# Latent attention: rotated and absorbed queries in five split passes over 192 rows

## What was changed

The tail of the latents (rows 128 to 191) is put twice into the 128 partitions of one transposed tile; rounded to fp32r in all 128, and then the lower 64 are overwritten with the low part. The tail weights are loaded twice, too, so that one pass with their high part makes high by high and low by high, and a second pass with their low part (zeros in the lower 64 rows) makes high by low. The first 128 rows take three passes. The fp32 copies of the latents that GpSimd kept and the DMA copies of the weights fall away. The weights of a pair are split one pair ahead: the high part on ScalarE before tile 2, the low part on VectorE at tile 3.

```diff
+def latent_queries(pe, g, out, cols):
+    split3(pe, out, (g.wq_s[:, 0, :], g.wq_s[:, 2, :]), (g.qat_h[:, 0, cols], g.qat_l[:, cols]), True, False)
+    pe.matmul(out, g.wq_s[:, 1, :], g.qat_h[:, 1, cols], start=False, stop=False)
+    return pe.matmul(out, g.wq_s[:, 3, :], g.qat_h[:, 1, cols], start=False, stop=True)
+
+def wq_low(v, g, raw, done):
+    v.tensor_tensor(g.wq_s[:, 2, :], raw[:, 0:P], g.wq_s[:, 0, :].bitcast(F32), ALU.subtract).then_inc(done, 1)
+    v.tensor_tensor(g.wq_s[0:QR1, 3, :], raw[0:QR1, P:2 * P], g.wq_s[0:QR1, 1, :].bitcast(F32),
+                    ALU.subtract).then_inc(done, 1)
...
 # projection stage, TensorE
-                    pe.wait_ge(lat_evac, 3 * t + 2)
+                    pe.wait_ge(lat_lo, 3 * t + 2)
...
                     for n in range(2):
-                        pe.matmul(ps_r[:, n, :], qat0[:], g.wr0[:, n * 512:(n + 1) * 512], start=True, stop=False)
-                        mm = pe.matmul(ps_r[:, n, :], qat1[:], g.wr1[:, n * 512:(n + 1) * 512], start=False, stop=True)
+                        cols = slice(n * 512, (n + 1) * 512)
+                        split3(pe, ps_r[:, n, :], (main_h, main_l), (wr_h[:, 0, cols], wr_l[:, 0, cols]), True, False)
+                        pe.matmul(ps_r[:, n, :], tail, wr_h[:, 1, cols], start=False, stop=False)
+                        mm = pe.matmul(ps_r[:, n, :], tail, wr_l[:, 1, cols], start=False, stop=True)
...
-            staged(4, pe, step)
+            unrolled(4, step)
...
 # ScalarE
-                    act.activation(qat0[:], ps_t[:, 0:P], ACT.Copy).then_inc(lat_evac, 1)
-                    act.activation(qat1[:], ps_t[0:QR1, P:2 * P], ACT.Copy).then_inc(lat_evac, 1)
+                    act.activation(g.qat_h[:, :, ds(t * P, P)], ps_t[:, 0:2 * P].rearrange("p (a c) -> p a c", a=2),
+                                   ACT.Copy).then_inc(lat_evac, 1)
...
-                        act.activation(g.wr0, g.wr0, ACT.Copy, scale=g.qnw0[:, 0:1]).then_inc(wr_scaled, 1)
-                        act.activation(g.wr1, g.wr1, ACT.Copy, scale=g.qnw1[:, 0:1]).then_inc(wr_scaled, 1)
+                        act.activation(wr_h[:, 0, :], g.wr0, ACT.Copy, scale=g.qnw0[:, 0:1]).then_inc(wr_hi, 1)
+                        act.activation(wr_h[:, 1, :], g.wr1, ACT.Copy, scale=g.qnw1[:, 0:1]).then_inc(wr_hi, 1)
...
 # VectorE; the first four lines once, in step 2, ahead of the sums for the norm
+                    v.scalar_tensor_tensor(wr_l[:, 0, :], g.wr0, g.qnw0[:, 0:1], wr_h[:, 0, :].bitcast(F32),
+                                           ALU.mult, ALU.subtract).then_inc(wr_lo, 1)
+                    v.scalar_tensor_tensor(wr_l[0:QR1, 1, :], g.wr1[0:QR1, :], g.qnw1[0:QR1, 0:1],
+                                           wr_h[0:QR1, 1, :].bitcast(F32), ALU.mult, ALU.subtract).then_inc(wr_lo, 1)
...
                     v.tensor_tensor(kck[:, 0, :], krc[:], krs[:], ALU.add).then_inc(kr_done, 1)
+                if three:
+                    t = i - 2
+                    v.wait_ge(lat_evac, 2 * t + 2)
+                    v.tensor_tensor(g.qat_l[:, ds(t * P, P)], ps_t[:, 0:P], g.qat_h[:, 0, ds(t * P, P)].bitcast(F32),
+                                    ALU.subtract).then_inc(lat_lo, 1)
+                    tail = g.qat_h[QR1:P, 1, ds(t * P, P)]
+                    v.tensor_tensor(tail, ps_t[QR1:P, P:2 * P], tail.bitcast(F32), ALU.subtract).then_inc(lat_lo, 1)
+                    v.tensor_tensor(g.kt_l[:, :, ds(t * P, P)], ps_t[:, 2 * P:4 * P].rearrange("p (a c) -> p a c", a=2),
+                                    g.kt_h[:, :, ds(t * P, P)].bitcast(F32), ALU.subtract).then_inc(lat_lo, 1)
+                if two:
+                    t = i - 1
                     v.wait_ge(rrms_done, t + 1)
-                    v.tensor_scalar(qa[:], ps_a[:, 0:QL], rrms[:, 0:1], None, ALU.mult).then_inc(latents_done, 1)
+                    v.tensor_scalar(qa[:], ps_a[:, 0:P], rrms[:, 0:1], None, ALU.mult).then_inc(latents_done, 1)
+                    v.tensor_scalar(qtail[:], ps_a[:, P:QL].rearrange("p (o c) -> p o c", o=1).broadcast_to([P, 2, QR1]),
+                                    rrms[:, 0:1], None, ALU.mult).then_inc(latents_done, 1)
                     v.tensor_scalar(kck[:, 1, :], ps_a[:, QL:QL + KL], rrms[:, 1:2], None,
                                     ALU.mult).then_inc(latents_done, 1)
-                if three:
-                    t = i - 2
-                    v.wait_ge(lat_evac, 3 * t + 3)
-                    v.tensor_tensor(g.kt_l[:, :, ds(t * P, P)], ps_t[:, 2 * P:4 * P].rearrange("p (a c) -> p a c", a=2),
-                                    g.kt_h[:, :, ds(t * P, P)].bitcast(F32), ALU.subtract).then_inc(key_lo, 1)
...
 # GpSimd
-                if three:
-                    t = i - 2
-                    pool.wait_ge(lat_evac, 3 * t + 2)
-                    pool.tensor_copy(g.qat0[:, ds(t * P, P)], qat0[:]).then_inc(qat_kept, 1)
-                    pool.tensor_copy(g.qat1[:, ds(t * P, P)], qat1[:]).then_inc(qat_kept, 1)
...
 # heads, TensorE: one half of the queries of the next pair
-                pe.matmul(out, wq0[:], g.qat0[:, cols], start=True, stop=False)
-                pe.matmul(out, wq1[:], g.qat1[:, cols], start=False, stop=True).then_inc(query_done, 1)
+                latent_queries(pe, g, ps_s[:, half, lt.FREE_BANK, :],
+                               slice(half * 512, (half + 1) * 512)).then_inc(query_done, 1)
...
 # heads, ScalarE ahead of tile WEIGHTS_AT = 2
+            def weights_high(n):
+                if not (isinstance(n, int) and n == 1):
+                    act.wait_ge(query_done, 2 * n - 2)
+                act.activation(g.wq_s[:, 0:2, :], g.wq[:, ds(n, 1), :].rearrange("p o (a c) -> p (o a) c", a=2),
+                               ACT.Copy).then_inc(q_hi, 1)
...
 # heads, VectorE
+                    if i == lt.WEIGHTS_AT + 1 and not last:
+                        v.wait_ge(q_hi, 5 * n + 6)
+                        wq_low(v, g, g.wq[:, ds(n + 1, 1), :].squeeze(1), wq_lo)
```

More of the change, by code:

```diff
@@ L26 @@
 WH_N = QL + KL + KL + D
+QD = QL + QR1
+WD_N = WH_N + QR1
 NE, FI = 8, 176
@@ L238, in latent_projections @@
         rrms = b.sb("rrms", [P, 2])
-        qa = b.sb("qa", [P, QL])
+        qa = b.sb("qa", [P, P])
         kck = b.sb("kck", [P, 3, DR])
@@ L242, in latent_projections @@
         krs = b.sb("krs", [P, DR])
-        qat0 = b.sb("qat0", [P, P])
-        qat1 = b.sb("qat1", [QR1, P])
+        qtail = b.sb("qtail", [P, 2, QR1])
+        wr_h = b.sb("wr_h", [P, 2, H * DR], F32R)
+        wr_l = b.sb("wr_l", [P, 2, H * DR], F32R)
         rot = g.u_space[:, 2048:3072].rearrange("p (h c) -> p h c", c=DR)
@@ L253, in latent_projections @@
         ps_q = b.ps("ps_q", [P, 2, 512])
-        wh = b.sb("wh", [P, 2, WH_N])
+        wh = b.sb("wh", [P, 2, WD_N])
         wh_loaded = b.sem("wh_loaded")
@@ L258, in latent_projections @@
         wa_split = b.sem("wa_split")
-        wr_scaled = b.sem("wr_scaled")
+        wr_hi = b.sem("wr_hi")
+        wr_lo = b.sem("wr_lo")
         xt_hi = b.sem("xt_hi")
@@ L271, in latent_projections @@
         lat_evac = b.sem("lat_evac")
-        key_lo = b.sem("key_lo")
-        qat_kept = b.sem("qat_kept")
+        lat_lo = b.sem("lat_lo")
         rope_mm = b.sem("rope_mm")
@@ L287, in load @@
                     sp.wait_ge(w_done, p)
-                sp.dma_start(wh[:], dram["wh"][ds(p, 1)].squeeze(0)).then_inc(wh_loaded, 16)
+                src = dram["wh"][ds(p, 1)].squeeze(0)
+                sp.dma_start(wh[:, :, 0:QL], src[:, :, 0:QL]).then_inc(wh_loaded, 16)
+                sp.dma_start(wh[:, :, QL:WD_N], src[:, :, P:WH_N]).then_inc(wh_loaded, 16)
             load(0, True)
@@ L298, in first_queries @@
             def first_queries():
-                pe.wait_ge(qat_kept, 2 * NT)
+                pe.wait_ge(lat_lo, 3 * NT)
+                pe.wait_ge(wr_lo, 4)
                 pe.wait_ge(w_evac, 3 * NP)
@@ L304, in first_queries @@
                 for half in range(2):
-                    cols = slice(half * 512, (half + 1) * 512)
-                    pe.matmul(g.ps_first[:, half, :], g.wq[:, 0, 0:P], g.qat0[:, cols], start=True, stop=False)
-                    pe.matmul(g.ps_first[:, half, :], g.wq[0:QR1, 0, P:2 * P], g.qat1[:, cols], start=False, stop=True)
+                    latent_queries(pe, g, g.ps_first[:, half, :], slice(half * 512, (half + 1) * 512))
             def step(i, one, two, three, four, least):
@@ L316, in step @@
                     if least >= 2:
-                        pe.wait_ge(latents_done, 2 * t)
+                        pe.wait_ge(latents_done, 3 * t)
                         pe.wait_ge(kr_parts, 2 * t)
@@ L325, in step @@
                     t = i - 2
-                    pe.wait_ge(latents_done, 2 * t + 2)
+                    pe.wait_ge(latents_done, 3 * t + 3)
                     pe.wait_ge(key_copied, t + 1)
                     if least >= 3:
[L329 to L332, removed]
```

(83 more changed lines are left out.)

14 lines of the change are left out of this document (3 added, 11 removed).

## What the kernel has to compute

```python
q = rmsnorm(hidden_states @ Wq_a, q_norm_w) @ Wq_b          # latent of 192, then 16 heads x 192
q_pass, q_rot = (q[..., :D_NOPE], q[..., D_NOPE:])          # 128 and 64
kv = rmsnorm(hidden_states @ Wkv_a, kv_norm_w) @ Wkv_b      # latent of 64
k_pass, v = (kv[..., :D_NOPE], kv[..., D_NOPE:])
q_rot = apply_rope(q_rot, cos, sin)
k_rot = apply_rope(k_rot, cos, sin)
scores = jnp.einsum('bqhd,bkhd->bhqk', qf, kf) * scale      # causal mask, softmax, values, Wo
```

## The kernel as it stood

| | |
|---|---|
| time, median of 3 | 1290.27 us |
| profiled execution, its time | 1287.96 us |
| its span | 1286.2 us |
| granted clock, mean | 0.968 |
| PE busy | 1167.0 us (91%) |
| DVE busy | 786.0 us (61%) |
| ACT busy | 700.7 us (54%) |
| POOL busy | 355.0 us (28%) |
| PE busy, 40 to 60 us (projection stage) | 20.00 us |
| DVE busy there | 15.85 us |
| PE busy, 114.5 to 360 us (heads) | 228.32 of 245.5 us |
| DVE, ACT busy there | 186.56, 176.05 us |

### One profiled run, no edit

One profiled execution on the slowest core, in us unless ns is written; L12 is line 12 of the kernel. 1 busy time (PEld: TensorE's weight loads), 2 busy tenths in 40 slices (PEclk: granted clock), 3 DMA queues, 4 the chain that ended last, 5 costly groups with the idle time before them and its releaser, 6 DMA issues. The chain is left out here.

```text
span 1286.2 us, 22336 instructions
## 1 busy us (share of the span) xinstructions
PE 1167.0 (91%) x7132; PEld 969.7 (75%) x7132; DVE 786.0 (61%) x1872; ACT 700.7 (54%) x1519; POOL 355.0 (28%) x353
## 2 busy tenths in 40 slices
PE   5979999999998889998989998879999987998898
PEld 3537787777777789996879998757777766885687
DVE  3757787777877455654435665577777865336521
ACT  3546776777776245553325554448888875323122
POOL 2653332213300310000000001216767735332122
PEclk9999999999999989998999999989999997998799
DMA  4200000000000500000000000010010200000000
GB/s 159 74 22 4 18 21 19 7 20 17 20 3 16 169 33 0 0 1 1 1 25 1 0 0 3 1 49 18 17 34 17 82 2 27 1 1 11 1 1 33
DMA packets 12877, 29.83 MB, mean 23 GB/s; under 512 B 2448, under 2 KB 7872, under 8 KB 12160
## 3 DMA queue, kind: packets, MB, share of 16 engines
q1 hardware_dynamic: 11568, 27.86, 7.1%
q10 hardware_dynamic: 1232, 0.98, 0.3%
HBM read 23.36 MB, written 1.11 MB: 19 GB/s over the span
## 5 line engine op out<-in xcount | busy, mean ns | idle before, releaser
L941 DVE TENSOR_REDUCE a_negmax<-a_ps_s 128x1 f32<-128x128 f32 (+7 forms) x128 | 95.8, 748 | 51.4 <-PE a_ps_s L797 50.2
L888 ACT ACTIVATE a_pt_h<-h_ps_first 128x512 fp32r<-128x512 f32 (+1 forms) x192 | 86.4, 486 | 57.1 <-PE h_ps_first L806 57.1
L966 DVE TENSOR_TENSOR a_pt_l<-h_ps_first,a_pt_h 128x512 fp32r<-128x512 f32 (+1 forms) x192 | 100.5, 550 | 20.0 <-ACT a_pt_h L888 17.3
L2043 ACT ACTIVATE f_w_l<-c_ps_t 128x512 fp32r<-128x512 f32 x144 | 86.1, 598 | 38.6 <-PE c_ps_t L1974 32.4
L876 ACT ACTIVATE g_space<-a_ps_s,a_negmax 128x128 f32<-128x128 f32 (+7 forms) x128 | 95.1, 743 | 15.8 <-DVE a_negmax L941 13.6
L2173 POOL TENSOR_TENSOR f_w2f_l<-g_space,f_w_l 128x512 fp32r<-128x512 f32 x67 | 85.6, 1289 | 58.3 <-ACT g_space L2050 57.9
L66 PE MATMUL m_ps_b<-m_w_h,m_xt_h 128*128 128x352 f32 (+1 forms) x288 | 99.5, 346 | 2.0 <-DVE m_xt_l L1303 2.0
L806 PE MATMUL h_ps_first<-g_ident,g_space 128*128 128x128 f32 x576 | 85.5, 275 | 15.9 <-DVE a_pt_l L966 15.9
L67 PE MATMUL m_ps_b<-m_w_l,m_xt_h 128*128 128x352 f32 (+1 forms) x288 | 94.8, 329 | 0.0
L68 PE MATMUL m_ps_b<-m_w_h,m_xt_l 128*128 128x352 f32 (+1 forms) x288 | 94.5, 328 | 0.0
L1281 ACT ACTIVATE m_silu<-m_ps_b 128x176 f32<-128x176 f32 x144 | 43.9, 316 | 91.6 <-PE m_ps_b L68 90.8
(11 more groups left out here) (377 smaller groups left out, 3535.3 us busy)
## 6 DMA issues: line engine op xcount, KB each, us to landing
a_wh<-wh SPq DMA_DIRECT2D x8, 576.0 KB, 3.7
g_space<-a_rows SPq DMA_DIRECT2D x16, 256.0 KB, 3.8
f_w_h<-c_qq SPq DMA_DIRECT2D x14, 256.0 KB, 3.6
g_space<-w SPq DMA_DIRECT2D x8, 397.0 KB, 5.0
c_qq<-w SPq DMA_DIRECT2D x1, 2048.0 KB, 8.5
mr_w_raw<-w SPq DMA_DIRECT2D x1, 1536.0 KB, 9.3
g_X<-x SPq DMA_DIRECT2D x1, 1024.0 KB, 5.8
g_space<-wb SPq DMA_DIRECT2D x1, 1024.0 KB, 4.7
```

Of the source, the lines that this page charges most:

```text
L888: act.activation(pt_h[:, lt.row(u) + k0:lt.row(u) + k1, i % 2 * P:(i % 2 + 1) * P], ps_t[:, lt.slot(s, job), 0:(k1 - k0) * P].rearrange("p ...
L941: v.tensor_reduce(negmax[:, i % lt.SLOTS_P:i % lt.SLOTS_P + 1], ps_s[:, i % 2].rearrange("p a c -> p (a c)")[:, 0:(q + 1) * P], AX, ALU.ma ...
L966: v.tensor_tensor(pt_l[at], ps_t[:, lt.slot(s, job), 0:(k1 - k0) * P].rearrange("p (k c) -> p k c", c=P), pt_h[at].bitcast(F32), ALU.subtr ...
L2043: act.activation(p_h[t % nj.SLOTS_P], bank, ACT.Exp).then_inc(high_done, 1)
```

## Measured

The kernel now needs 1.3% more time.

The kernel before took 1286.01 us (median of four runs), the changed kernel 1304.05 us (four runs, 1300.9 to 1305.14). The ratio is 1.013 with a 95% interval of 1.0096 to 1.0163: slower by 1.3%. The kernel before had been put at 1290.27 us on its first three runs; the fourth brought its median down by 4.3 us.

What follows compares the result with a forecast made beforehand. TensorE was taken to bound both changed stages, with a ring of waits beside it in the projection stage. -9.5 - 1.9 + 10 and small start changes were put at -1 to -4 us off 1290.27: 1287 us, range 1276 to 1297.

Steps and rivals of the forecast that it cites:

- the ring of product, transposes, rotation and norm: Projection stage: products wait for VectorE's low parts, start 3.0 us later, end 1.1 us later, in each of some seven tiles.
- The 2.3 us more for the one split of the rotated weights: Projection stage: splitting the rotated weights costs VectorE about 2.3 us once, an estimate.
- the predicted 10: Projection stage: 10 us lost, from 1.1 us more in each of some seven tiles plus about 2.3 us for splitting weights.
- TensorE now has gaps there, but I expect no lower clock for them: Projection stage: TensorE gets idle gaps while products wait for low parts, with no clock loss expected.
- its way to the other side: Gaps in the projection stage lower TensorE's clock, or the weight split stalls the heads, and the gain there halves: 1296 us.
- The gain of 9.5 us in the heads: Absorbed queries: 0.9 us less over 14 halves, 12.6 us on the path; weight split may return a fourth, leaving 9 to 10.
- The 1.9 us for the first queries: The first queries, also computed with split passes, give 1.9 us once.
- the 0.5 us at the start: Start of the kernel: small changes of up to 0.5 us.

## Looking back

### Why the prediction was wrong

The forecast was 1287 us with a range up to 1297, some 3 us less than the 1290.27 us then on record for the kernel before; the changed kernel took 1304.05 us, 18 us (1.3%) more than the kernel before, which took 1286.01 us. The main cause of the measured outcome is a new wait: the rotated queries' products on TensorE now wait for low parts that VectorE makes only behind its rotation sum and key sum. TensorE waited 19.2 us for them in the projection stage, more than its shorter products could give back (1.7 us in each of seven tiles), and the stage ended 18.0 us later (110.6 instead of 92.6 us). Estimated from the traces, about 7.9 us of it is the wait and about 10.5 us the lower clock that came with it, less 0.4 us at the start. With those two subtractions put at the front of VectorE's step and nothing else changed, the stage ended at 92.5 us and the kernel took 1287.62 us, level with the kernel before.

- **The wait in the ring of product, transposes, rotation and norm was seen, and its size was about right.** The prediction said that the products would start 3.0 us later in each step and end 1.1 us later, 7.7 us in seven tiles. With the wait in place and the clock kept full by filler passes, the seven tiles took about 7.9 us longer than before (71.8 against 63.9 us from the projection behind the first tile's products to the end of the stage). The 2.3 us more for the one split of the rotated weights did not show: VectorE spent 2.4 us on it (21.65 to 24.04 us), and that projection still began 0.4 us earlier than before (28.27 against 28.71 us). The stage with the fillers ended 10.8 us later than before, close to the predicted 10, but by luck: 2.9 us of it is a late start of that trace, with weights that came 0.70 us late and slow passes in the first tile.
- **"TensorE now has gaps there, but I expect no lower clock for them" is the step that failed.** The granted clock went from 1.00 to 0.82 in the stretch from 30 to 92 us. TensorE stood idle for 2.0 to 2.9 us in each steady step and for 4.1 us in the last, and within the passes that followed, their distance went from 0.24 to 0.42 us. Filling the gaps with ten useless passes a tile brought the clock back to 1.00 and the kernel from 1304.05 to 1297.06 us. The stage ended 7.2 us sooner; counted from the same projection in both traces it was 10.5 us shorter (82.3 to 71.8 us), which is the price of the clock (an estimate from one trace of each). That the passes do not do it themselves is shown by the kernel with the early low parts, where they run at 1.00 from 60 to 90 us, and by the kernel with plain fp32 products behind the same wait, where the clock was 0.77. The Trainium skill, page "TensorE: Matmul & The Clock Gate", part on the HAM clock gate, says that "the default state is throttled, and activity releases the throttle"; the traces agree, with 0.82 in the stage with gaps and 1.00 with the gaps filled. The prediction had this as its way to the other side, at 1296 us with half of the heads' gain lost; both halves of it came, and more.
- **The gain of 9.5 us in the heads was mis-sized; it measured 0.3 us.** The queries of a pair are computed in two halves, and these did shrink, from 2.05 to 1.2 us of TensorE. But the prediction put all 14 of them on the path. Only the first half of each pair had ScalarE waiting for it; the second comes 3.4 us behind it in either kernel, since ScalarE has its own work in between. With the weight split left out the heads gained 6.0 us, which is what the passes are worth. The split of the weights gave back 5.7 us, and the prediction had allowed about 3: in two of six measured pairs a subtraction of 0.28 us took 2.6 us beside a GpSimd multiplication, and those pairs took 41.6 and 42.1 us where the others took 39.2 to 39.5 (before: 40.0). How many are held changes from trace to trace. With the same heads behind an earlier or later start, the kernels with early low parts and with fillers held one, and their heads took 325.8 and 325.5 us, a gain of 2.5 and 2.8 us; in the kernel with fp32 products two were held and the heads took 331.1 us, a loss of 2.8 us. No trace of these heads comes near 9.5 us of gain.
- **The 1.9 us for the first queries were not there.** They did shrink (4.1 to 2.4 us), but what follows them, the last transposes of rotated queries, waits for VectorE's last rotation sum as well, which ended at 90.30 us before, 0.1 us ahead of the old queries' end. From the end of the last tile's products to those transposes it was 5.0 us before (85.39 to 90.43) and 5.1 us after (103.37 to 108.50).
- **The sum itself does not give the forecast.** The terms -9.5, -1.9 and +10 make -1.4 us, with the 0.5 us at the start about -1 to -2, which is 1289 us and not 1287. This did not decide the outcome: 1304.05 us is far from both.

Added up in the profiled spans, the first two as estimated above: 7.9 us for the wait, 10.5 for the clock, -0.4 up to the projection behind the first tile's products, -0.3 in the heads and -2.4 in parts the change does not touch make the 15.3 us between 1286.2 and 1301.5.

### What to carry to other kernels

When a product is split into high and low parts, the subtraction that makes the low part stands between the producer and TensorE: put it in the program of its engine at the place where its input is ready, not beside the work it resembles. A shorter product that leaves TensorE idle in each step can lose twice, by the wait and then by a clock that falls for the work behind it; ask of each new gap what the clock will do, and look at the distance of equal passes to see it. A saving counts only where the next engine is waiting for it, so check each instance (here the first half and the second half of the queries) in the idle times, before multiplying.

### What the runs showed of the hardware

- With idle gaps of 2.0 to 2.9 us, one in each step of 10.0 to 11.9 us, the mean granted clock was 0.82 from 30 to 92 us. With fillers, and gaps of at most 0.5 us ahead of the products, it was 1.00 from 30 to 90 us. With the low parts early, passes went from 0.23 to 0.43 us apart near 48 us, behind an idle stretch of 1.71 us that ended at 46.28 us.
- VectorE and GpSimd hold each other up in some pairings. A subtraction of VectorE with two operands in SBUF, 0.28 us otherwise, took 2.58 or 2.59 us when a GpSimd multiplication of 2.35 us started 0.09 us after it in the changed kernel, and in the kernel with fillers another one (L236) took 2.44 us, 0.06 us behind the multiplication's start:

```profile
274.98 2.35 POOL L1065 TENSOR_TENSOR a_u<-a_u,g_space 128x1024 f32 x1
275.04 2.44 DVE L236 TENSOR_TENSOR h_wq_s<-a_u,h_wq_s 128x128 fp32r<-128x128 f32 x1
```

  It is not confined to two operands: the norm's scaling, which reads one tensor (and two numbers a row) from SBUF, took 0.40 us alone (at 19.65 us of the kernel before) and 0.82 us at 48.17 us, where the rotation's multiplication on GpSimd ran from 46.47 us for 2.37 us. And GpSimd was held as well: its power on 128x1 took 0.54 us alone (at 20.88 us) and 1.56 us beside VectorE's rotation sum:

```profile
49.74 1.22 DVE L457 TENSOR_TENSOR a_qr<-a_qr,a_u 128x1024 f32<-128x1024 f32 x1
49.81 1.56 POOL L117 TENSOR_TENSOR a_ln_rstd<-a_ln_var_eps,g_neg_half 128x1 f32<-128x1 f32 x1 [0.97 <-DVE a_ln_var_eps L113]
```

  VectorE instructions that read PSUM kept their time beside such a multiplication (a maximum over 896 columns took 1.07 us at 187.57 us of the kernel before, with the multiplication running from 186.51 for 2.38 us; in the changed kernel it took 1.07 us with GpSimd idle). The Trainium skill, page "VectorE: DVE Perf Modes", section "Two Vector instructions with no wait between them", tells of a second SBUF read interface of VectorE, used by an instruction with two SBUF inputs, or by one in a 2-port perf mode, and shared with GpSimd; the 2.58 us against 0.28 agree with that. Whether the norm's scaling ran in such a mode is not shown, and that the interface is the reason was not tested apart; it was only seen in which instructions were held.
